# A vision tower whose k-stacking transfers are issued by ScalarE instead of the sync engine

## The diff under test

The sync engine now issues q's six transfers alone and waits for q's split alone (one count less of `low_done`). ScalarE issues k's six transfers from two new entries in its table: those of the first half group in slot 3, those of the second in slot 7, each after that slot's exponential and `oraw` copy, and so ahead of the next slot's exponential. The semaphores that the scores wait for are the same.

```diff
 ACT_AT = {
...
-    3: [("high", 1, 2), ("oraw", 0, 0)],
+    3: [("high", 1, 2), ("oraw", 0, 0), ("stack", 1, 0)],
     5: [("oT", -1, 1), ("high", 1, 3), ("max", 0, 2)],
-    7: [("oraw", 0, 1)],
+    7: [("oraw", 0, 1), ("stack", 1, 1)],
...
             def stack(n, a):
 
-                upto(sp, low_done, 4 * n + 2 * a + 2)
+                upto(sp, low_done, 4 * n + 2 * a + 1)
                 upto(sp, s_ready, 4 * G * (n - 1))
                 upto(sp, st_ready, 4 * G * (n - 1))
-                for t, (dst, which) in enumerate(((qs, QPARTS), (ks, KPARTS))):
-                    for r, part in enumerate(which):
-                        sp.dma_start(dst[HD * r:HD * r + HD, n % 2, :, 2 * a:2 * a + 2, :].rearrange("d h j w -> d h (j w)"),
-                                     flat(parts[:, t, part, 2 * a:2 * a + 2, :])).then_inc(stacked[a], 16)
+                for r, part in enumerate(QPARTS):
+                    sp.dma_start(qs[HD * r:HD * r + HD, n % 2, :, 2 * a:2 * a + 2, :].rearrange("d h j w -> d h (j w)"),
+                                 flat(parts[:, 0, part, 2 * a:2 * a + 2, :])).then_inc(stacked[a], 16)
...
+            def stack_keys(n, a):
+                upto(act, low_done, 4 * n + 2 * a + 2)
+                upto(act, s_ready, 4 * G * (n - 1))
+                upto(act, st_ready, 4 * G * (n - 1))
+                for r, part in enumerate(KPARTS):
+                    act.dma_start(ks[HD * r:HD * r + HD, n % 2, :, 2 * a:2 * a + 2, :].rearrange("d h j w -> d h (j w)"),
+                                  flat(parts[:, 1, part, 2 * a:2 * a + 2, :])).then_inc(stacked[a], 16)
...
+                    elif what == "stack":
+                        stack_keys(m, a)
```

## The computation

```
for i in range(DEPTH):                                   # 4 layers, 64 images
    y = layernorm(h, ln1_w[i], ln1_b[i])
    qkv = (y @ qkv_w[i] + qkv_b[i]).reshape(B, NTOK, 3, HEADS, hd)
    q, k, v = qkv.transpose(2, 0, 3, 1, 4)
    attn = softmax(einsum('bhnd,bhmd->bhnm', q, k) * scale, axis=-1)
    o = einsum('bhnm,bhmd->bhnd', attn, v)
    h = h + (o.transpose(0, 2, 1, 3).reshape(B, NTOK, DIM) @ proj_w[i] + proj_b[i])
    h = h + mlp(layernorm(h, ln2_w[i], ln2_b[i]))
```

## The kernel as it stood

| what | value |
|---|---|
| median of 3 runs | 7814.33 us (7790.76 to 7829.71) |
| span of the profiled execution | 7831.7 us |
| mean granted TensorE clock of that execution | 0.888 |
| busy in 400 to 3300 us, inside the tower (2900 us) | PE 2562.12, DVE 2260.88, ACT 1599.62, POOL 776.94 us |
| granted clock and DMA share in the same stretch | 0.91 and 0.38 |

### One profiled run, no edit

One profiled execution on the slowest core, in us unless ns is written; L12 is line 12 of the kernel. 1 busy time (PEld: TensorE's weight loads), 2 busy tenths in 40 slices (PEclk: granted clock), 3 DMA queues, 4 the chain that ended last, 5 costly groups with the idle time before them and its releaser, 6 DMA issues. The chain is left out here.

```text
span 7831.7 us, 210914 instructions
## 1 busy us (share of the span) xinstructions
PE 6593.8 (84%) x81726; PEld 5036.9 (64%) x81726; DVE 6650.3 (85%) x24235; ACT 3258.4 (42%) x6997; POOL 1886.3 (24%) x2655
## 2 busy tenths in 40 slices
PE   8798899889999989547777777678898898899898
PEld 8566666666666666335555555457777777777777
DVE  1688877887777778689999999879999999999998
ACT  0355555555555555335555555422222222222221
POOL 0222222222222222234444444410110110111010
PEclk9799998998998999768888888879999999999898
DMA  7434343343333444000000000000000000000000
GB/s 209 51 52 61 55 56 52 58 59 56 52 52 52 54 57 58 14 4 5 5 5 5 5 5 5 18 23 11 11 9 11 11 9 11 11 9 11 11 9 9
DMA packets 335660, 245.52 MB, mean 31 GB/s; under 512 B 36150, under 2 KB 333401, under 8 KB 334332
## 3 DMA queue, kind: packets, MB, share of 16 engines
q1 hardware_dynamic: 334716, 232.82, 18.2%
HBM read 61.50 MB, written 13.04 MB: 10 GB/s over the span
## 5 line engine op out<-in xcount | busy, mean ns | idle before, releaser
L580 DVE TENSOR_REDUCE negmax<-S 99x4 f32<-99x788 f32 x1024 | 997.6, 974 | 412.0 <-PE S L344 408.9
L467 ACT ACTIVATE probs<-ST 99x792 f32<-99x792 f32 x1024 | 850.4, 830 | 713.3 <-PE ST L354 701.5
L1393 PE MATMUL f_IN<-f_zT,f_wd 128*128 128x256 f32 x3200 | 827.5, 406 | 0.6 <-ACT f_act L1470 0.6
L1405 PE MATMUL f_AA<-f_hotp,f_hot 64*128 64x32 bf16 x38400 | 549.6, 175 | 281.9 <-DVE f_act L1667 234.7
L1405 PEld LDWEIGHTS f_AA<-f_hotp,f_hot 64*128 64x128 bf16 x38400 | 513.1, 94 | 383.1 <-issue 365.7
L344 PE MATMUL S<-ks,qs 96*99 96x198 bf16 x4096 | 597.2, 272 | 188.6 <-DMA ks<-parts 134.4
L1418 PEld LDWEIGHTS f_OT<-f_wu,f_act 128*128 128x128 f32 x6400 | 732.4, 192 | 6.0 <-issue 0.9
L1418 PE MATMUL f_OT<-f_wu,f_act 128*128 128x128 f32 x6400 | 732.9, 275 | 0.8 <-issue 0.8
L344 PEld LDWEIGHTS S<-ks,qs 96*99 96x99 bf16 x4096 | 409.4, 136 | 447.6 <-DVE negmax L580 160.9
L1393 PEld LDWEIGHTS f_IN<-f_zT,f_wd 128*128 128x128 f32 x3200 | 596.0, 198 | 147.5 <-issue 50.8
L879 PE MATMUL a_SC<-a_kT,a_qm 128*128 128x198 f32 (+1 forms) x1716 | 501.0, 458 | 197.9 <-ACT a_kT L957 173.9
(11 more groups left out here) (185 smaller groups left out, 12874.3 us busy)
## 6 DMA issues: line engine op xcount, KB each, us to landing
qs<-parts SPq DMA_DIRECT2D x768, 99.0 KB, 3.9
ks<-parts SPq DMA_DIRECT2D x768, 99.0 KB, 4.6
xbuf<-x_in SPq DMA_DIRECT2D x64, 588.0 KB, 4.5
f_hx<-tokens SPq DMA_DIRECT2D x50, 128.0 KB, 3.2
f_hr<-tokens SPq DMA_DIRECT2D x50, 128.0 KB, 3.2
out<-f_hr SPq DMA_DIRECT2D x50, 128.0 KB, 1.8
qs<-mrows SPq DMA_DIRECT2D x256, 9.3 KB
tokens<-h SPq DMA_DIRECT2D x64, 49.5 KB
```

The costliest lines, as they stand in the source:

```text
L467: A.activation(probs[:, p].rearrange("p h k w -> p h (k w)"), ST[:, :, 0:2 * W], ACT.Exp, scale=float(HD) ** -0.5).then_inc(st_taken, 1)
L580: V.tensor_reduce(negmax[:, j, :, 2 * p:2 * p + 2].rearrange("p q h -> p h q"), S[:, :, 0:2 * W].rearrange("p h (q k) -> p h q k", q=2)[:, ...
L1393: mm = nc.tensor.matmul(IN[k % 2][:, m * STEP:m * STEP + STEP], wd[:, 2 * k + m, :], zT[:, par, :], start=True, stop=True)
L1405: mm = nc.tensor.matmul(AA[slot][c][:, t * NP:t * NP + NP], hot[64 * c:64 * c + 64, g % 2, tt // TL, :, tt % TL], hotp[64 * c:64 * c + 64, ...
```

## On the chip

Slower: a run takes 7.6% more time than it did.

The changed kernel takes 8406.63 us (median of 4 runs, 8396.23 to 8414.41) against 7807.23 us for the kernel before: a ratio of 1.076, 95% interval 1.0722 to 1.0797. It is 599 us slower, more than three times the loss that was forecast.

A forecast was written before the change was run, and what follows sets the result against it. The prediction saw no engine full in the tower: PE, ScalarE and VectorE hold one another in a loop. A net loss of about 2.8 us a group, times 63 groups, 176 us, gave 7,990 us, range 7,820 to 8,120.

The forecast's parts named there:

- The direction and its cause: Tower: k's issues hold ScalarE about 3.6 us per stack, delaying exponentials and PE; slower by over 0.5%, chance 0.77.
- the clock, counted as nothing: TensorE's clock in the tower: PE idles longer, so its clock hardly gains; no time was added for it.
- A term mis-sized: the idle time: PE in the tower: 2.5 to 3.9 us lost a group, say 2.8, times 63 groups, 176 us.
- The first hold: Ahead of the exponential of 1513.96: starts 3.6 us late, replaces 2.1 us of waiting, about 1.5 us lost.
- The second: Ahead of the exponential of 1526.16: of 3.6 us, some 1 to 2.4 left after the gap to 1529.56.
- The wait that was to be saved: Scores waiting for k's transfers once a group: 134.4 us in all, about 2.1 us in each of 64 groups.
- The rival that did not come: ScalarE issues without stopping, exponentials stay, most of 134.4 us goes: about 7,700 us; faster by over 0.5%, chance 0.15.

## Afterwards

### Why the prediction was wrong

**The direction and its cause were right.** The forecast was that six transfer issues in ScalarE's stream hold up the exponential behind them, that this goes through PE, which takes its work in order, and that it costs more than the wait for k's transfers that it saves. Measured: the exponentials behind the issues came 3.83 us late on average (478.6 us in 125 times), and with k's issues put back on the sync engine, and q's early start kept, the kernel took 7752.5 us instead of 8406.63. Seven plain copies on ScalarE in the same two places, with no transfer issued from it, took 8323.99 us, 530 us over the kernel before. So the main cause of the 599 us is ScalarE held ahead of two exponentials a group, through what PE then loses: the idle time itself and the lower clock behind it. The Trainium skill, "Perfetto Trace Analysis", section "DMA Instruction — HWDGE (DVE, Sync)", has the issuing sequencer free for its next instruction only when the descriptors are made and the last increments pushed; the trace agrees, with six issues over at 1550.88 and the exponential at 1550.98.

**The step that failed: the clock, counted as nothing.** The forecast added up waits only; of TensorE's clock it said that it "hardly gains" and put no loss in the sum. Measured: from the first exponential to the last, the tower's stage went from 2975 to 3560 us, and 301 of these 585 us are PE busy for longer with the same matmuls, at a mean granted clock of 0.82 instead of 0.91. Behind each of the two waits in a group (4.6 and 3.4 us in the one looked at) the clock was 0.50 for 6.5 and 16 us. With PE given useless matmuls through these waits, and ScalarE held as before, the granted clock in the tower was 1.00 and the loss fell from 599 to 235 us. That fall is not the clock's share alone, as the filling also mended slow stretches that the kernel before had. By the busy and idle times of the stage the lower clock is about as large a part of the loss as the idle time. With the 284 us of added idle time alone the kernel would have come to about 8,091 us (an estimate: 7807 + 284), inside the forecast range of 7,820 to 8,120 us.

**A term mis-sized: the idle time.** The forecast was 2.5 to 3.9 us more idle time of PE in a group, 2.8 as the likeliest, 176 us in all. PE's idle time in the stage grew by 284 us, 4.4 us in each of 64 groups. The first hold was put at 3.6 us, less the 2.1 us of waiting that it replaces; PE in fact waited 4.3 us there on average (272.0 us in 63 times). The second was to be absorbed down to 1 to 2.4 us by PE's other work between the exponential and the next transposed scores; PE waited 2.6 us there on average (159.0 us in 62 times, from 2.02 to 4.05). In the group that the forecast read, part of that other work ran at the low clock. The matmuls for v took 1.98 us there, in the kernel before:

```profile
1527.75 1.98 PE L325 MATMUL WK<-wts,yT 128*99 128x128 f32 x8
```

In the group of the changed kernel looked at they took 1.12 us, which left more of the hold bare:

```profile
1564.86 1.12 PE L324 MATMUL WK<-wts,yT 128*99 128x128 f32 x8
```

With only the first hold left the kernel took 8102.32 us, which puts 350 us on the first and 311 on the second, measured against the run with all issues on the sync engine and q's earlier (661 us in all): neither was absorbed.

**The wait that was to be saved went, and brought little.** PE's wait for k's transfers fell from 134.4 to 12.1 us, as forecast. With all transfers on the sync engine and only q's started earlier it fell to 10.7 us, but the waits for the rows of the maxima and for the negated maxima grew by 47 and 65 us, and PE's idle time in the stage hardly changed (299 to 291 us). The 61 us that this run gained go with a higher clock, 0.95 instead of 0.91 in the stage.

**The rival that did not come:** ScalarE handing its issues over without stopping. Its issues took 0.62 us each at the median, those of the sync engine 0.60.

What stays open: why the clock was lower behind the issues than behind copies of nearly the same length (70 us), and how the waits of other engines share the rest.

### What to carry to other kernels

A transfer issue is an instruction of the engine that issues it: before moving six of them, multiply their time on the present queue and look for that much slack ahead of the next instruction of the new engine, not for a low busy share. ScalarE was at 42%, but PE already waited 0.52 us for the first of the two exponentials, and behind the second only 2.6 us passed before PE's next transposed scores (1526.99 to 1529.56). The Trainium skill, "Perfetto Trace Analysis", section "DMA Optimizations", suggests spreading transfers over sync, scalar and GPSIMD where making the descriptors is the limit. Here the sync engine was not at that limit: 24 issues a group, 0.60 us each at the median, are about 14 of 46 us (an estimate). Moving half of them cost 599 us, because the engine that took them sits in the loop that sets the pace, while an earlier wait count on the sync engine alone gained 61 us. When a change makes PE idle for some microseconds at a time, price the matmuls behind the gap at the lower clock as well as the gap.

### What the runs showed of the hardware that was not expected

- The cost of a hold grew faster than the hold. Copies holding ScalarE for 3.21 us twice a group lost 303 us, those for 3.83 us lost 530 us: 79 us more of hold, 227 us more of time, by one run each on two chips. Between these two runs PE's waits for the exponentials grew by 71 us (372.5 to 443.5) and PE's busy time in the whole program by 140 us (6661.7 to 6801.8). The granted clock of the stage was 0.89 with the shorter hold and 0.84 with the longer.
- After waits of 4.6 and 3.4 us the clock stayed at 0.50 for 6.5 us the one time and for 16 us the other. No run here tells what made the difference. In the kernel before, a wait of 1.79 us already had low-clock matmuls right behind it: four score matmuls in 0.89 us.
- Work that nothing reads made a kernel faster: 90 and 60 extra matmuls a group, 501 us of PE in all, took the changed kernel from 599 to 235 us over the kernel before. The Trainium skill, "TensorE: Matmul & The Clock Gate", section "Part 1: The HAM clock gate", has the low clock as the resting state, which activity lifts; the trace agrees, with 1.00 in the tower when the waits are filled and 0.82 from the first exponential to the last when they are not.
